# Loads with a semaphore each, statistics ahead of the weights, and weight sums spread over the steps of a fused attention kernel

**Profile.** One profiled execution on the slowest core, in us unless ns is written; L12 is line 12 of the kernel. 1 busy time (PEld: TensorE's weight loads), 2 busy tenths in 40 slices (PEclk: granted clock), 3 DMA queues, 4 the chain that ended last, 5 costly groups with the idle time before them and its releaser, 6 DMA issues.

```text
span 1555.4 us, 36699 instructions
## 1 busy us (share of the span) xinstructions
PE 1402.9 (90%) x11709; PEld 1253.6 (81%) x11709; DVE 1260.4 (81%) x3006; ACT 1021.1 (66%) x3243; POOL 364.0 (23%) x683
## 2 busy tenths in 40 slices
PE   5789999999969997899999999999999999966776
PEld 4668888888859996689889889889898898955554
DVE  4877777777647775889999999999999999955887
ACT  3557888887745553777667667667667667624776
POOL 1122222222115663212212212112112111102332
PEclk8889999999978998999999999999999999986999
DMA  7500000000000000000000000000000000000112
GB/s 240 153 2 0 0 0 0 0 0 0 1 1 1 0 0 0 1 1 2 1 0 0 0 0 0 0 0 0 0 0 0 0 0 1 1 1 14 68 61 75
DMA packets 23745, 24.23 MB, mean 16 GB/s; under 512 B 1936, under 2 KB 23056, under 8 KB 23568
## 3 DMA queue, kind: packets, MB, share of 16 engines
q1 hardware_dynamic: 23696, 23.61, 4.9%
HBM read 15.21 MB, written 8.39 MB: 15 GB/s over the span
## 4 chain that ended last, share of the span: by engine, by line
PE 60%; DVE 16%; ACT 15%; issue 7%; DVEq 1%; POOL 1%; ACTq 0%; DMA 0%; SPq 0%; POOLq 0%
PE bank L1360 11%; ACT probs L907 9%; PE bank L1386 9%; PE bank L1373 7%; PE bank L1177 3%; PE bank L1447 3%; PE bank L1270 2%; PE bank L1261 2%; PE bank L1248 2%; PE bank L1436 2%; PE bank L1302 2%; PE bank L1314 2%; PE bank L1316 2%; PE bank L1315 2%; DVE negtop L629 2%
## 5 line engine op out<-in xcount | busy, mean ns | idle before, releaser
L907 ACT ACTIVATE probs<-bank,negtop 128x128 f32<-128x128 f32 x512 | 185.6, 414 | 47.6 <-DVE negtop L632 47.5
L280 POOL TENSOR_TENSOR var_eps<-mv,eps_tile 128x2 f32<-128x2 f32 x128 | 48.5, 379 | 560.2 <-DVE mv L268 560.2
L296 ACT ACTIVATE h<-x_all,shift,rstd 128x256 f32 (+1 forms) x256 | 139.8, 596 | 29.5 <-POOL shift L286 29.5
L1386 PE MATMUL bank<-wout_hi,headsT_hi 128*128 128x258 f32 x512 | 150.9, 295 | 0.0
L493 POOL TENSOR_TENSOR var_y<-mv_y,eps_tile 128x2 f32<-128x2 f32 x32 | 16.6, 518 | 570.9 <-DVE mv_y L775 570.9
L1386 PE MATMUL bank<-wout_lo,headsT_hi 128*128 128x258 f32 x512 | 144.5, 282 | 0.0
L1386 PE MATMUL bank<-wout_hi,headsT_lo 128*128 128x258 f32 x512 | 144.3, 282 | 0.0
L1373 PE MATMUL bank<-probsT,whs 128*128 128x128 f32 x1024 | 136.2, 276 | 0.0
L907 ACT ACTIVATION_READ_ACCUMULATOR probs<-bank,negtop 128x1 f32 x512 | 129.5, 253 | 0.0
L1373 PEld LDWEIGHTS bank<-probsT,whs 128*128 128x128 f32 x1024 | 124.5, 192 | 0.5
L1360 PE MATMUL bank<-wh_hi,hT_hi 128*128 128x512 f32 x256 | 107.3, 419 | 2.0 <-ACT probs L1009 1.4
(11 more groups left out here) (231 smaller groups left out, 4651.8 us busy)
## 6 DMA issues: line engine op xcount, KB each, us to landing
x_all<-in_x SPq DMA_DIRECT2D x32, 256.0 KB, 2.8
out_x<-x_all SPq DMA_DIRECT2D x32, 256.0 KB, 2.1
wh<-in_L_gnn_W_heads SPq DMA_DIRECT2D x2, 512.0 KB, 7.6
a_heads<-in_L_gnn_a_heads SPq DMA_DIRECT2D x1, 1024.0 KB, 10.5
wout<-in_L_gnn_W_out SPq DMA_DIRECT2D x1, 1024.0 KB, 11.6
raw<-in_L_gnn_W SPq DMA_DIRECT2D x1, 512.0 KB, 5.4
ffn<-in_L_gnn_w SPq DMA_DIRECT2D x2, 256.0 KB, 7.8
consts<-in_shape_consts SPq DMA_DIRECT2D x1, 322.5 KB, 2.8
```

What stands on the lines that cost most here:

```text
L280: nc.gpsimd.tensor_tensor(var_eps[:, p, :], mv[:, p, :, 1], eps_tile[:, :], ALU.add).then_inc(s.norm, 1)
L296: last = nc.scalar.activation(h[:, p, c, :], x_all[:, bass.ds(g * G + c, 1), :].rearrange("p a d -> p (a d)"), ACT.Relu, bias=shift[:, p, ...
L907: last = nc.scalar.activation(probs[:, r, i, :], bank[4 + r][:, i * N:(i + 1) * N], ACT.Exp, bias=negtop0[:, r, i:i + 1], scale=float(DH) ...
L1386: last = nc.tensor.matmul(bank[5 + c][:, 0:D + 2], src[:, i, o, c, :], w[:, k, :], start=(k == 0 and src is headsT_hi and w is wout_hi), s ...
```

**Starting point.**

- time, median of 3 runs: 1557.47 us (1556.51 to 1558.09)
- profiled execution, its time: 1557.43 us
- profiled execution, its span: 1555.4 us
- busy: PE, PEld, DVE, ACT, POOL: 90%, 81%, 81%, 66%, 23% of the span
- granted clock, 23 to 110 us: 0.86
- granted clock, 120 to 360 us: 1.00
- DMA, 0 to 20 us: 270 GB/s
- first DMA issue: 0.75 us
- first statistics (bn_stats of two graphs, moments of two): at 17.17 us, 0.75 and 0.25 us
- one product or sum of 128x512 in late_part(1): 0.68 and 0.69 us

**Task.**

```python
def gnn0(h, adj, Wq, bq, Wk, bk, Wv, bv, Wo, bo):   # 8 heads of 32
    q, k, v = (split_heads(h @ W.T + b) for W, b in ((Wq, bq), (Wk, bk), (Wv, bv)))
    scores = einsum('bhqd,bhkd->bhqk', q, k) / sqrt(32)
    attn = softmax(where(adj == 0, -inf, scores))
    return merge_heads(einsum('bhqk,bhkd->bhqd', attn, v)) @ Wo.T + bo

h = maximum(layernorm(x), 0); x = x + gnn0(h, adj, ...)
h = maximum(layernorm(x), 0); x = x + degree_and_neighbour_sum(h, adj, W, b)
h = maximum(layernorm(x), 0); x = x + two_layer_GAT_with_ffn(h, adj, W_heads, a_heads, W_out, a_out, w1, w2, ...)
h = maximum(layernorm(x), 0); x = x + GAT(h, adj, W, a)
```

**Modification.** The first loads get semaphores of their own (ident, each weight, adj, the bias rows), x of group 0 goes second into the queue and x of group 1 behind the weights; adj and four small rows are loaded through ScalarE's queue. The part of consts that only a later stage reads moves to the later loads. The statistics of groups 0 and 1 are taken ahead of the weights on VectorE; the split of the weights, the masks and the product of the value bias with Wo move into steps -1 and 0. The weights are transposed into banks 4 to 7. ScalarE executes a small copy first. The four lumps of late sums become 18 products and 18 sums, one product and one sum in each step from 2 to 19, within the step; the masks of later stages are made in step 1, and one copy in step 20. VectorE's steps up to 21 are written out for that, instead of being in the loop. The bodies of `late_masks` and `masks` are those of before.

```diff
-        FIRST_LOADS, LATER_LOADS = [], []
...
+        LATER_LOADS = []
...
+        load(consts[:, N + 5:], shape_consts[:, N + 5:])
         load(raw1[:, :, :], L1_gnn_W.rearrange("(c p) e -> p c e", p=N))
...
         load(a3_rows, L3_gnn_a.rearrange("s o e -> s (o e)").partition_broadcast(N))
...
+        ROWS_LOADED, LATER_LOADED = 16 * 5, 16 * len(LATER_LOADS)
+        MASKS_DONE, BV_DONE, BO_DONE = 2, 3, 6
+        LATE_FIRST = 2
+        LATE_DONE = 4 + 8 * H2 + 4 + 1
...
         def _(sp):
-            for dst, src in FIRST_LOADS:
-                sp.dma_start(dst, src).then_inc(loads_done, 16)
-            for g in range(2):
-                sp.dma_start(x_group(g), x_d[:, g * G:(g + 1) * G, :]).then_inc(x_loaded[g], 16)
+            sp.dma_start(consts[:, 0:N + 5], shape_consts[:, 0:N + 5]).then_inc(ident_loaded, 16)
+            sp.dma_start(x_group(0), x_d[:, 0:G, :]).then_inc(x_loaded[0], 16)
+            for i, w in enumerate((L0_gnn_Wq, L0_gnn_Wk, L0_gnn_Wv, L0_gnn_Wo)):
+                sp.dma_start(raw[:, i], w.rearrange("(c p) d -> p c d", p=N)).then_inc(w_loaded[i], 16)
+            sp.dma_start(x_group(1), x_d[:, G:2 * G, :]).then_inc(x_loaded[1], 16)
+            sp.dma_start(bo_row[:, 0, :], L0_gnn_bo.partition_broadcast(N)).then_inc(rows_loaded, 16)
             for dst, src in LATER_LOADS:
...
-            pool.wait_ge(dve_setup, BO_DONE)
             def step0(at):
+                if isinstance(at.t, int) and at.t == 0:
+                    pool.wait_ge(dve_setup, BO_DONE)
                 bias_pool(pool, 0, at, bo_row)
...
-            dve.wait_ge(loads_done, LOADED)
             dve.wait_ge(pool_setup, 1)
...
-            for i, dst in ((1, wkT_hi), (3, woT)):
-                dve.wait_ge(weights_T, i + 1)
-                nc.vector.tensor_copy(dst[:, :, :], bank[i][:, :].rearrange("p (c o) -> p c o", c=2)).then_inc(weights_dve, 1)
-            dve.wait_ge(weights_act, 2)
-            dve.wait_ge(weights_dve, 1)
-            for i, lo, hi in ((0, wqT_lo, wqT_hi), (1, wkT_lo, wkT_hi), (2, wvT_lo, wvT_hi)):
+            def key_weights():
+                dve.wait_ge(weights_T, 2)
+                nc.vector.tensor_copy(wkT_hi[:, :, :], bank[5][:, :].rearrange("p (c o) -> p c o", c=2)).then_inc(weights_dve, 1)
+                dve.wait_ge(weights_act, 1)
+                low_weights(4, wqT_lo, wqT_hi)
+            def low_weights(i, lo, hi):
                 nc.vector.tensor_tensor(lo[:, :, :], bank[i][:, :].rearrange("p (c o) -> p c o", c=2), hi[:, :, :].bitcast(FP32),
                                         ALU.subtract).then_inc(weights_dve, 1)
-            dve.wait_ge(weights_T, 5)
-            link(nc.vector.tensor_tensor(bo_row[:, 0, :], bank[7][:, 0:D], bo_row[:, 0, :], ALU.add))
...
+            def other_weights():
+                dve.wait_ge(weights_dve, 1)
+                low_weights(5, wkT_lo, wkT_hi)
+                dve.wait_ge(weights_act, 2)
+                low_weights(6, wvT_lo, wvT_hi)
+            def masks():
+                dve.wait_ge(adj_loaded, 16)
+                link(nc.vector.tensor_copy(adj_f[:, :], adj_i[:, :]))
+                nc.vector.tensor_copy(ident_bf[:, :], ident)
+                for i in range(4):
+                    nc.vector.tensor_scalar(hide0[:, i, :], adj_f[:, :], 0.0, HIDE, ALU.is_equal, ALU.mult)
+                link(nc.vector.tensor_scalar(edge[:, :], adj_f[:, :], 0.0, 0.0, ALU.not_equal, ALU.add, accum_out=edges[:, :]))
+                assert count[0] == MASKS_DONE
+            def value_bias():
+                dve.wait_ge(weights_T, 4)
+                nc.vector.tensor_copy(woT[:, :, :], bank[7][:, :].rearrange("p (c o) -> p c o", c=2)).then_inc(weights_dve, 1)
+                dve.wait_ge(rows_loaded, ROWS_LOADED)
+                for c in range(KC):
+                    last = nc.vector.tensor_scalar(bv_wide[:, c, :], ones[:, :], bv_c[:, c:c + 1], None, ALU.mult)
+                link(last)
+                assert count[0] == BV_DONE
+                link(nc.vector.reciprocal(poison[:, :], edges[:, :]))
+                link(nc.vector.tensor_scalar(poison[:, :], poison[:, :], 0.0, None, ALU.mult))
+            def output_bias():
+                dve.wait_ge(weights_T, 5)
+                link(nc.vector.tensor_tensor(bo_row[:, 0, :], bank[2][:, 0:D], bo_row[:, 0, :], ALU.add))
+                assert count[0] == BO_DONE
...
+            def late_masks():
+                dve.wait_ge(later_loads_done, LATER_LOADED)
+                for k in range(4):
...
+            def late_product(t):
+                j = t - LATE_FIRST
+                if 0 <= j < 2 * H2:
+                    late(nc.vector.tensor_tensor(prod4, wh[:, :, j % H2, :], av[:, j % H2, j // H2:j // H2 + 1, :].broadcast_to([N, KC, D]), ALU.mult))
+                if 2 * H2 <= j < 4 * H2:
+                    k = slice(j % H2 * KC, (j % H2 + 1) * KC)
+                    late(nc.vector.tensor_tensor(prod4, wout[:, k, 0:D], a_out_rows[:, j // H2 - 2:j // H2 - 1, :].broadcast_to([N, KC, D]), ALU.mult))
+                if 4 * H2 <= j < 4 * H2 + 2:
+                    s = j - 4 * H2
+                    late(nc.vector.tensor_tensor(prod3, w3[:, :, 0:F3], a3_rows[:, s:s + 1, :].broadcast_to([N, KC, F3]), ALU.mult))
+            def late_sum(t):
+                j = t - LATE_FIRST
+                if 0 <= j < 2 * H2:
+                    late(nc.vector.reduce_sum(wh_f[:, :, j], prod4, AX.X))
+                if 2 * H2 <= j < 4 * H2:
+                    late(nc.vector.reduce_sum(wout[:, j % H2 * KC:(j % H2 + 1) * KC, D + j // H2 - 2], prod4, AX.X))
+                if 4 * H2 <= j < 4 * H2 + 2:
+                    late(nc.vector.reduce_sum(w3[:, :, F3 + j - 4 * H2], prod3, AX.X))
+                if j == 4 * H2 + 2:
                     late(nc.vector.tensor_copy(wh_f[:, :, 2 * H2:4 * H2], wh_f[:, :, 0:2 * H2]))
...
                 if f:
+                    if not positive(g):
+                        value_bias()
                     dve.wait_ge(k_full, g + 1)
...
                 stats_written(dve, 0, at)
+                if isinstance(at.t, int) and at.t == -1:
+                    key_weights()
+                if isinstance(at.t, int):
+                    late_product(at.t)
                 if b:
...
                                             hT_hi[:, :, :, :].bitcast(FP32), ALU.subtract).then_inc(hT0_lo, 1)
+                if isinstance(at.t, int) and at.t == 1:
+                    late_masks()
+                if isinstance(at.t, int):
+                    late_sum(at.t)
+                if isinstance(at.t, int) and at.t == -1:
+                    other_weights()
+                    masks()
+                if isinstance(at.t, int) and at.t == 0:
+                    output_bias()
                 if b:
...
                                             ALU.add).then_inc(pre[0].x, 1)
-                if isinstance(at.t, int) and 0 <= at.t < 4:
-                    late_part(at.t)
-            run_steps(dve, NG, step0)
+            run_steps(dve, NG, step0, deepest=LATE_FIRST + 4 * H2 + 3)
             assert late_count[0] == LATE_DONE
...
                 if f:
+                    if not positive(g):
+                        act.wait_ge(rows_loaded, ROWS_LOADED)
                     act.wait_ge(q_full, g + 1)
...
                 if n:
+                    if not positive(gn):
+                        high_weights(2, wvT_hi)
                     act.wait_ge(hT0_full, gn + 1)
...
+            def high_weights(i, dst):
+                act.wait_ge(weights_T, i + 1)
+                nc.scalar.copy(dst[:, :, :], bank[4 + i][:, :].rearrange("p (c o) -> p c o", c=2)).then_inc(weights_act, 1)
+            act.dma_start(adj_i[:, :], adj).then_inc(adj_loaded, 16)
+            for dst, src in ((bq_c, L0_gnn_bq), (bk_c, L0_gnn_bk), (bv_c, L0_gnn_bv), (b1_c, L2_gnn_b1)):
+                act.dma_start(dst[:, :], src).then_inc(rows_loaded, 16)
             act.wait_ge(pool_setup, 1)
-            act.wait_ge(loads_done, LOADED)
...
+            nc.scalar.copy(warm[:, :], pow_half[:, :])
+            high_weights(0, wqT_hi)
             run_steps(act, NG, step0)
...
         def _(pe):
-            pe.wait_ge(loads_done, LOADED)
+            pe.wait_ge(ident_loaded, 16)
             for i in range(4):
+                pe.wait_ge(w_loaded[i], 16)
                 for k in range(KC):
                     for c in range(KC):
-                        last = nc.tensor.transpose(bank[i][:, (k * KC + c) * N:(k * KC + c + 1) * N], raw[:, i, c, k * N:(k + 1) * N], ident)
+                        last = nc.tensor.transpose(bank[4 + i][:, (k * KC + c) * N:(k * KC + c + 1) * N], raw[:, i, c, k * N:(k + 1) * N], ident)
                 last.then_inc(weights_T, 1)
-            pe.wait_ge(dve_setup, BV_DONE)
-            pe.wait_ge(weights_dve, 2)
-            for k in range(KC):
```

(54 more changed lines are left out.)

**Outcome.** Faster: a run takes 1.5% less time than it did.

| | before | after |
|---|---|---|
| time, median of 4 runs | 1556.99 us (1554.97 to 1558.09) | 1534.7 us (1531.2 to 1535.32) |
| profiled execution, its time | 1557.43 us | 1534.9 us |
| profiled execution, its span | 1555.4 us | 1533.1 us |
| last x of the first stage written at | 456.86 us | 437.23 us |
| first statistics of the second stage | 461.05 us | 440.68 us |

The ratio is 0.9854, with a 95% interval of 0.9835 to 0.9872: 22.3 us faster by the medians. Of the 22.3 us between the spans, 20.4 are there when the second stage begins (461.05 - 440.68); the other 1.9 came in later stages, which the change doesn't touch. In the five profiled executions of this document the stretch from there to the end, with the same code in all, took between 1090.8 and 1094.4 us, so 1.9 us is within its own scatter.

The account below looks back on a forecast made before the run. The prediction took the first stage's steady steps as bound by TensorE, with gains where that isn't yet so: 9 us (start) + 22 (late sums) - 3 (short slots and masks, low clock) = 28 us, giving 1529.5 us, range 1524 to 1535.5.

Parts of the forecast that it names:

- The late sums: First stage, steps 0 to 4: spreading the lumps of sums saves 22 us, less 1.5 for short slots and masks.
- The two terms of the forecast: Late sums: 4.39 us of TensorE idle behind the first lump, and 17.6 us over the next four steps.
- 1.5 us for these masks and for short slots together: First stage: 1.5 us taken off the gain for slots that are too short and the masks of step 1.
- The first projection: Start of the first stage: group 1 of x lands near 9 us, first projection near 13.5, 10 us earlier.
- 9 us for the start: Start: first projection 10 us earlier, less about 1 us for the bias product and other work moved behind it.
- The 1.5 us taken off for a low clock: Early steps: 1.5 us taken off the gain because they ran at a granted clock of 0.86, not 1.00.
- The other side: 16 steps each grow 1.4 us (22 us), later loads hold step 1 up by 13: 1561.5 us; slower, chance 0.02.

**Why the prediction was right, and where its sum was wrong.**

The measured 1534.7 us lies inside the range of 1524 to 1535.5, near its upper end, and the kernel is faster, as forecast. The forecast gain was 28 us, the measured one 22.3. The main cause of the gain is the spreading of the late sums: with the sums spread alone, and the start as before, the kernel took 1537.96 us against 1558.6, 20.6 us less. The new start, forecast at 9 us, added only 1 to 2 us to that, which these runs can't tell from nothing. That the time still fell inside the range is partly luck: in the profiled execution 1.9 us of the gain came in the later stages, in which nothing was changed. Without them the time would be about 1536.6 us, outside the range.

- **The late sums, forecast at 22 us less 1.5 for short slots: right in total.** Alone they brought 20.6 us. Before, each of steps 0 to 3 ended with 5.8 to 6.8 us of masks and sums on VectorE, 25.4 us together, and the next step's kT and probsT (the transposed keys and softmax weights, which TensorE needs) waited for them: TensorE stood idle for 4.39 us in step 1, and four steps took 67.25 us instead of 49.7. Afterwards the product runs in the time in which VectorE waited for ScalarE's last exponentials, and the sum in the time in which it waited for the attention product. A step with both takes 12.48 instead of 12.42 us, so over 18 steps the pieces cost about 1 us. The two terms of the forecast were off in opposite directions: with the sums spread alone, step 0 got 6.8 us shorter (the forecast had 4.39, TensorE's idle time), and the next four steps 14.6 (the forecast had 17.6).

- **Step 1 stays long.** It took 16.76 us in the kernel after, not 12.42. Part of that are the masks for later stages, which now stand in it: TensorE's attention product ended at 44.6 us, and VectorE, busy with the masks until 46.2, took it over at 46.27. By these rows that is an estimated 1.7 us. The prediction took off 1.5 us for these masks and for short slots together; that was somewhat small, as the slots cost about 1 us besides. A wait of 2.0 us for ScalarE's exponentials stands in step 1 too.

- **The first projection, forecast 10 us earlier, near 13.5: right, even too small.** It came at 11.97 instead of 23.66 us, 11.7 us earlier. The working doesn't quite add up to its result: 1.6 MB at 270 GB/s after 0.75 us is 6.7 us and not 9, and the instructions that it names behind 9 us end at 12.1 and not 13.5. The 9 us were right (9.04), and so was 12.1 for what stands behind them. The bias product, the masks and the rest that moved behind it cost nothing there: kT of step 0 started at 15.79 instead of 28.56.

- **9 us for the start, counted as if an earlier first projection made every later step earlier: this step failed.** (That the whole saves what the first stage saves did hold, with 20.4 of 22.3 us.) The next work of VectorE in step 0, behind kT, is the statistics of group 2, and x of that group was still the first load behind 5.4 MB of later loads, issued at 21.22 us and used at 28.40. VectorE waited 11.73 us for it, with hT_lo of group 1 (the low part of its transposed input, for the next projection) and the maxima of group 0 (for the exponentials) behind it. Before, the same statistics ran at 29.36 without any wait, as the start was slow enough to hide the load. By the first exponentials of ScalarE the 11.7 us were gone: they began at 34.27 us after, 33.31 before. With the late sums left in lumps, the new start alone took 1554.03 us against 1558.6, so it was worth 4.6 us there and not 9; on top of the spread sums it was worth 1 to 2 (22.3 less 20.6 us by the medians, 1.1 by the ratios). The two parts don't add up, since 4.6 and 20.6 are more than 22.3. With x of group 2 put ahead of the later loads and x of group 3 among them, the changed kernel took 1524.74 us, 11.4 us less by the ratios, and the wait was gone. Nothing else was changed, so that wait is what the start had lost. The kernel was then 33.9 us faster than before (1558.6 - 1524.74), more than the 28 of the forecast.

- **How it could have been seen.** The timeline of SyncE's queue of the kernel before shows the loop of x loads, x of group 2 first, starting at 22.03 us:

```profile
22.03 50.25 SPq L452 DMA_DIRECT2D x_all<-in_x  x30
```

The change moves that by less than 1 us, to 21.22, while VectorE comes to the statistics of group 2 nearly 13 us earlier (behind kT at 15.79 instead of 28.56). The prediction followed x of groups 0 and 1 through the queue, and took no account of the next. The Trainium skill, DMA: Bandwidth & Descriptors, section on queues, rings and completion order, says that each DMA engine takes the descriptors of one ring in order. The trace agrees: the last load ahead of x of group 2 was issued at 19.35 us and landed 8.4 us later, at about 27.8, and x of group 2 was used at 28.40. The issues themselves took long as well: 0.41 to 0.47 us each for the first nine of the queue, but 1.54 and 1.74 us for two of 1 MB behind them, and 4.18 us for that of a_out (3.57 in the kernel before).

- **The 1.5 us taken off for a low clock.** The prediction expected early steps to stay at the 0.86 of before. In the kernel after it was 0.70 from 20 to 30 us, in which TensorE was idle for 9.79 us, 0.79 from 30 to 40, and 1.00 from 40 to 110. With x of group 2 early, step 1 ran at 0.90 and not 1.00, and was as long (16.74 against 16.76 us). So the term had nothing to stand for here. With the sums spread alone the clock was 1.00 from 23 to 110 us, so part of the 20.6 us may be TensorE's higher clock and not VectorE's shorter steps; the runs don't part the two.

- **The other side, 35 us lost to pieces that don't fit and to the wait for the later loads in step 1: none of it came.** The pieces cost 0.06 us a step and not 1.4, and the masks of step 1 followed the instruction ahead of them without a wait. The forecast also counted 16 such steps, where the change has 18.

- **Open.** The 4.6 us of the new start with the sums in lumps (3.0 to 6.5) may be partly an earlier arrival of x of group 2 (26.79 in that execution, 28.40 in the one with the whole change, statistics at 29.36 before). How far this arrival varies between executions of one kernel wasn't measured. In two executions with the old start, the wait for the first loads ended at 10.80 us and at 12.36, so a scatter of this size is there. The 1.9 us between the spans that came in the later stages have no cause in the change that the traces show.

**What to carry to other kernels.**

When the start of a software pipeline is made earlier, follow every operand of the first two or three steps back through its load queue, and not only that of the first step: the next transfer behind the bulk loads becomes the wall that a slow start had hidden. Put the loads in the order in which the steps ask for them, and bulk data for later stages behind the first prefetches: here that was worth 11.4 us. Work that has no deadline belongs in the short idle slots of a steady step, one piece in front of each wait, and not in a lump at a step's end, where the next step's first instruction waits for it: here that was worth 20.6 us.

**What the runs showed of the hardware.**

A tiny VectorE instruction took 7.6 times as long when GpSimd ran a large one. The timeline of all engines of the kernel after:

```profile
31.92 0.70 POOL L286 TENSOR_TENSOR rstd<-var_eps,pow_half 128x2 f32<-128x2 f32 x1
...
32.35 0.17 DVE L665 TENSOR_SCALAR negtop<-negtop 128x4 f32<-128x4 f32 x1
...
33.13 1.28 POOL L313 TENSOR_TENSOR x_all<-x_all,bo_row 128x512 f32<-128x512 f32 x1
33.14 1.30 DVE L665 TENSOR_SCALAR negtop<-negtop 128x4 f32<-128x4 f32 x1
...
35.06 0.17 DVE L665 TENSOR_SCALAR negtop<-negtop 128x4 f32<-128x4 f32 x1
```

The same scaling of 128x4 took 0.17 us with GpSimd idle (at 35.06) and 1.30 us beside GpSimd's bias sum, and ended with it (34.44 and 34.41 us). The masks of the later stages (four instructions of 128x128) took 1.57 us beside such a sum at 43.56, and 0.62 in the kernel before. A reduction of VectorE out of a bank took its usual 0.69 us beside such a sum, at 30.37 us. The Trainium skill, SBUF — State Buffer, section on who interferes with whom, says that VectorE's fast modes with two ports and GpSimd take one pair of ports in turns, for a whole instruction, and names tensor_scalar among those that can enter such a mode and tensor_reduce as one that can't on trn2. The trace agrees on tensor_scalar beside the large sum. It doesn't show it beside GpSimd's small rstd, where the scaling at 32.35 took 0.17 us although the two overlap by the trace's times. On tensor_reduce it agrees too, but that one read a bank and not SBUF, so it is a weak test.
